# Routed experts on TensorE: 47 tiles of 128 token rows, against 32 whole tiles and 8 pairs of 64-row tiles

### What does this kernel compute?

```python
logits = jnp.einsum('bsd,de->bse', tensor, Wr) + br
probs = jax.nn.softmax(logits, axis=-1)
topv, topi = jax.lax.top_k(probs, NUM_SELECTED)          # 2 of 16 banks
gate = jnp.sum(jax.nn.one_hot(topi, NUM_BANKS) * topv[..., None], axis=-2)
h = jax.nn.relu(jnp.einsum('bsd,edh->bseh', tensor, W1) + b1)   # 128 -> 512
y = jnp.einsum('bseh,ehm->bsem', h, W2) + b2                    # 512 -> 128
out = jnp.einsum('bse,bsem->bsm', gate, y)
...
x = _layernorm(x + attention(x))      # x: (8, 256, 128)
x = _layernorm(x + out)
```

### What was edited?

The loop now takes 32 whole tiles and then eight steps of two tiles of 64 rows, which may belong to different banks. The tables hold 48 columns: 32 whole tiles and 16 halves. In a pair step the token rows of each half are the stationary operand and the bank's first weights move past them (`spread`), 256 columns at a time, each half on its own 64 columns of the array; ScalarE copies the result, TensorE transposes it back (`turn_spread`), VectorE adds the biases and ScalarE does the ReLU. The down matmuls also run on two halves. The transpose of a pair step's rows is issued a step earlier. The two weight tensors are packed as one, and the second half's weights are loaded again from DRAM, 0.5 MB a pair, into buffers that are free by then. In the dispatch, GpSimd clears 128x128 elements before each scatter from the third chunk on and waits for that. Six idle matmuls stand ahead of the second tables, and four, not nine, ahead of the loop. The gate diagonals start at step 8, not 12.

```diff
-Q = (TOK * K2 + E * (P - 1)) // P
+S = P // 2
+FULL = TOK * K2 // P
+Q = FULL + E // 2
+QC = FULL + E
...
-DIAG_FROM = 12
-IDLE = 9
+IDLE = (6, 4)
...
+        w_pair = [t[:, 2 * F * m:2 * F * (m + 1)] for t in
+                  (z_sb[:, :, :].rearrange("p t d -> p (t d)"), v_sb[:, :, :].rearrange("p t d -> p (t d)"),
+                   neg_l[:, :, :].rearrange("p s w -> p (s w)"), h_sb[:, :, :].rearrange("p t d -> p (t d)"))
+                  for m in range(2)]
...
+        def pair(q):
+
+            return known(q) and q >= FULL
+
+        def column(q, u):
+
+            return FULL + 2 * (q - FULL) + u
+
+        def halves(u):
+            return slice(S * u, S * (u + 1))
+
+        def loop(engine, step):
+
+            for q in range(QE):
+                step(q, q % DEPTH, q // DEPTH)
+            with engine.Fori(QE // DEPTH, FULL // DEPTH - 1) as i:
+                for k in range(DEPTH):
+                    step(DEPTH * i + k, k, i)
+            for q in range(FULL - DEPTH, Q):
+                step(q, q % DEPTH, q // DEPTH)
 
...
+            def load_pair(j):
+
+                e = sp.value_load(bank[0:1, column(FULL + j, 1):column(FULL + j, 1) + 1], min_val=0, max_val=E - 1)
+                sp.dma_start(w_pair[j], w12[:, bass.ds(e * (2 * F), 2 * F)]).then_inc(pair_in[j], 16)
...
-            with sp.Fori(QE // DEPTH, Q // DEPTH) as i:
-                for k in range(DEPTH):
-                    fetch(DEPTH * i + k, k)
-            for q in range(DEPTH * (Q // DEPTH), Q):
+            for q in range(QE, FULL):
                 fetch(q, q % DEPTH)
+                if (q - QE) % 3 == 0:
+                    load_pair((q - QE) // 3)
+            for q in range(FULL, Q):
+                at = [address(column(q, u)) for u in range(2)]
+                sp.wait_ge(xt_done, q - DEPTH + 1)
+                sp.wait_ge(dst_ready, q - DEPTH + 1)
+                for u in range(2):
+                    sp.dma_start(xg[halves(u), q % DEPTH, :],
+                                 x_rows[bass.ds(at[u], S), 0:W]).then_inc(x_in[q % DEPTH], 16)
...
+            def gather_spread(q):
+
+                j = q - FULL
+                act.wait_ge(spread_done, j + 1)
+                act.wait_ge(up_high, q)
+                nc.scalar.activation(spread_sb[:, :], ps_spread[:, :], ACT.Copy).then_inc(spread_copied, 1)
+
+            def relu_pair(q, k):
+                act.wait_ge(relu_dve, 2 * (q + 1))
+                pre = hid[:, k % 2, :, :]
+                nc.scalar.activation(pre, pre, ACT.Relu).then_inc(relu_act, 1)
...
+                if pair(q):
+                    if q + 1 < Q:
+                        gather_spread(q + 1)
+                    relu_pair(q, k)
+                else:
+                    relu_high(q, k)
+                    if pair(known(q) and q + 1):
+                        gather_spread(q + 1)
+                if not known(q) or q >= QE:
+                    nc.scalar.activation(diag[:, bass.ds(q - QE, 1), :].rearrange("p o d -> p (o d)"),
+                                         views["ident"], ACT.Copy, scale=g12[:, bass.ds(q - QE, 1)])
...
+                        if c >= SPACED_FROM:
+                            nc.gpsimd.memset(pad_rows[:, 0:D], 0.0).then_inc(spaced, 1)
+                            pool.wait_ge(spaced, k - K2 * CHUNKS[SPACED_FROM][0] + 1)
...
-                    nc.vector.scalar_tensor_tensor(hot[:, lo:hi], iota, offs[:, r, 1:2], from_q[:, lo:hi], ALU.is_lt,
-                                                   ALU.mult).then_inc(hot_ready, 1)
-                    link(nc.vector.tensor_tensor(lead[:, r:r + 1], offs[:, r, 0:1], done[:, :], ALU.subtract))
-                    nc.vector.tensor_tensor(last_row[:, :], cnt[:, r:r + 1], views["end_row"][0:E, :], ALU.add)
+
+
+                    nc.vector.tensor_scalar(half_at[:, 0:1], ntl[:, 1:2], float(P), None, ALU.mult)
+                    link(nc.vector.tensor_copy(offs[:, r, :], ps_table[r][0:E, 0:4]))
+                    nc.vector.tensor_scalar(twice[:, :], offs[:, r, 3:4], 2.0, -float(FULL - QE), ALU.mult, ALU.add)
+                    nc.vector.tensor_scalar(from_q[:, lo:hi], iota, offs[:, r, 0:1], None, ALU.is_ge)
+                    nc.vector.tensor_tensor(lead[:, r:r + 1], offs[:, r, 0:1], done[:, :], ALU.subtract)
+                    link(nc.vector.scalar_tensor_tensor(half_at[:, 1:2], half_at[:, 0:1], views["first_row"][0:E, :],
+                                                        rest[:, 2:3], ALU.add, ALU.mult))
+                    nc.vector.scalar_tensor_tensor(place[:, :], twice[:, :], offs[:, r, 3:4], offs[:, r, 2:3], ALU.max,
+                                                   ALU.add)
+                    nc.vector.scalar_tensor_tensor(full_hot[:, lo:hi], iota, offs[:, r, 1:2], from_q[:, lo:hi],
+                                                   ALU.is_lt, ALU.mult)
                     link(nc.vector.scalar_tensor_tensor(base_row[:, r:r + 1], lead[:, r:r + 1], -float(P),
                                                         views["first_row"][0:E, :], ALU.mult, ALU.add))
+                    at = views["place"][0:E, lo:hi]
+                    nc.vector.tensor_scalar(half_hot[:, 0, lo:hi], at, place[:, :], rest[:, 2:3], ALU.is_equal, ALU.mult)
+                    nc.vector.tensor_scalar(half_hot[:, 1, lo:hi], at, place[:, :], half_at[:, 1:2], ALU.is_equal,
+                                            ALU.mult)
+                    link(nc.vector.scalar_tensor_tensor(want[:, 0, lo:hi], views["tile_rows"][0:E, lo:hi],
+                                                        base_row[:, r:r + 1], full_hot[:, lo:hi], ALU.add, ALU.mult))
+                    nc.vector.tensor_tensor(hot[:, lo:hi], full_hot[:, lo:hi], half_hot[:, 0, lo:hi],
+                                            ALU.add).then_inc(hot_ready, 1)
...
+                if pair(q):
+                    dve.wait_ge((up_low, up_high)[c], q + 1)
+                    at = column(q, 0)
+                    nc.vector.tensor_tensor(
+                        hid[:, k % 2, 2 * c:2 * c + 2, :].rearrange("p c (u t) -> p c u t", u=2),
+                        ps_h[c][:, 0:2 * P].rearrange("p (c u t) -> p c u t", c=2, u=2),
+                        by_q[:, 2 * c:2 * c + 2, at:at + 2].unsqueeze(3).to_broadcast([P, 2, 2, S]),
+                        ALU.add).then_inc(relu_dve, 1)
...
+                if pair(q):
+                    for u, e in enumerate(banks):
+                        ins = nc.vector.tensor_tensor(yo[halves(u), k, :], ps_y[k % 2][halves(u), 0:D],
+                                                      b2_sb[halves(u), bass.ds(e * D, D)], ALU.add)
+                    ins.then_inc(yo_ready, 1)
...
+                if known(q) and FULL < q + 3 < Q:
+                    copy_xt(q + 3, k + 3)
...
-            rows(0); offsets(1); tables(1); rows(1)
+            rows(0); offsets(1); idle(IDLE[0]); tables(1); rows(1)
...
+            def spread(q, k):
+
+                j = q - FULL
+                pe.reg_load(held_up, bank[0:1, column(q, 0):column(q, 0) + 1])
+                e = pe.snap(held_up, min_val=0, max_val=E - 1)
+                pe.wait_ge(xt_copied, q + 1)
+                pe.wait_ge(pair_in[j], 16)
+                if j:
+                    pe.wait_ge(spread_copied, j)
+                for m in range(2):
+                    cols = slice(2 * P * m, 2 * P * (m + 1))
+                    nc.tensor.matmul(ps_spread[halves(0), cols], xt[:, k % 2, halves(0)],
+                                     w_sb[:, bass.ds(e * (2 * F) + 2 * P * m, 2 * P)], start=True, stop=True)
+                    ins = nc.tensor.matmul(ps_spread[halves(1), cols], xt[:, k % 2, halves(1)], w_pair[j][:, cols],
+                                           start=True, stop=True, tile_position=(0, S))
+                ins.then_inc(spread_done, 1)
+
+            def turn_spread(q, k):
+
+                pe.wait_ge(spread_copied, q - FULL + 1)
+                pe.wait_ge(relu_dve, 2 * q)
+                if not pair(q - 1):
+                    pe.wait_ge(relu_act, q)
+                for c in range(FC):
+                    ins = nc.tensor.transpose(ps_h[c // 2][:, (c % 2) * P:(c % 2 + 1) * P],
+                                              spread_sb[:, c * P:(c + 1) * P], ident)
+                    if c % 2:
+                        ins.then_inc((up_low, up_high)[c // 2], 1)
+
             def down(q, k):
                 e = pe.snap(held[k % 2], min_val=0, max_val=E - 1)
                 pe.wait_ge(relu_dve, 2 * (q + 1))
+                rows = halves(0) if pair(q) else slice(0, P)
                 for c in range(FC):
-                    if c == FC // 2:
+                    if c == (0 if pair(q) else FC // 2):
                         pe.wait_ge(relu_act, q + 1)
-                    ins = nc.tensor.matmul(ps_y[k % 2][:, 0:D], hid[:, k % 2, c, :],
-                                           w2_sb[:, bass.ds(e * F + c * P, P)], start=c == 0, stop=c == FC - 1)
```

(97 more changed lines are left out.)

155 lines of the change are left out of this document (81 added, 74 removed).

### Where does the old version spend its time?

One profiled execution on the slowest core, in us unless ns is written; L12 is line 12 of the kernel. 1 busy time (PEld: TensorE's weight loads), 2 busy tenths in 40 slices (PEclk: granted clock), 3 DMA queues, 4 the chain that ended last, 5 costly groups with the idle time before them and its releaser, 6 DMA issues.

```text
span 190.9 us, 4928 instructions
## 1 busy us (share of the span) xinstructions
PE 162.9 (85%) x1128; PEld 140.4 (74%) x1129; DVE 107.6 (56%) x548; ACT 103.2 (54%) x278; POOL 91.1 (48%) x101
## 2 busy tenths in 40 slices
PE   0998959998447667799999999999999999996960
PEld 0436429773336667699999999999999999963860
DVE  0234788857676742466666666566666666620473
ACT  2264386353442303265657777777777787540273
POOL 5059420663687778434555455545454555560000
PEclk9999985555555555799999999999999999999996
DMA  5799999981122224122222221222122112005813
GB/s 149 182 336 246 384 431 424 410 345 55 41 84 82 69 86 133 62 66 65 70 60 64 60 58 38 60 75 63 38 76 69 58 52 80 0 6 144 322 56 137
DMA packets 16381, 25.00 MB, mean 131 GB/s; under 512 B 2752, under 2 KB 12104, under 8 KB 15216
## 3 DMA queue, kind: packets, MB, share of 16 engines
q1 hardware_dynamic: 13040, 19.36, 30.9%
q0 software_dynamic: 3040, 5.26, 8.1%
q10 hardware_dynamic: 288, 0.23, 0.4%
HBM read 17.48 MB, written 8.34 MB: 135 GB/s over the span
## 4 chain that ended last, share of the span: by engine, by line
PE 66%; DVE 8%; DMA 8%; issue 5%; POOL 5%; ACT 3%; SPq 1%; POOLq 0%; DVEq 0%; ACTq 0%
PE bank L1115 23%; PE bank L1127 22%; PE bank L1018 4%; PE bank L1103 3%; DMA con<-consts 3%; POOL h_beta L523 3%; DMA w_sb<-y_rows 2%; PE bank L1134 2%; POOL leaky L516 2%; DMA ht_sb<-h_t 2%; ACT h_beta L484 2%; PE bank L985 2%; PE bank L1075 2%; PE bank L994 2%; PE bank L1007 2%
## 5 line engine op out<-in xcount | busy, mean ns | idle before, releaser
L547 POOL DMA_INDIRECT y_rows<-yo,dst x47 | 46.2, 983 | 46.3 <-DVE yo L813 46.0
L1115 PE MATMUL bank<-xt,w_now 128*128 128x128 f32 x376 | 50.8, 278 | 0.6 <-DVE xt L797 0.5
L1127 PE MATMUL bank<-w_sb,hid 128*128 x376 | 49.5, 275 | 0.0
L1115 PEld LDWEIGHTS bank<-xt,w_now 128*128 128x128 f32 x376 | 46.0, 193 | 1.5 <-DVE xt L797 0.9
L1127 PEld LDWEIGHTS bank<-w_sb,hid 128*128 128x128 f32 x376 | 45.7, 192 | 0.0
L448 ACT ACTIVATE hid<-bank,by_q 128x128 f32<-128x128 f32 x94 | 29.4, 364 | 27.6 <-PE bank L1115 27.5
L536 POOL DMA_INDIRECT x_rows<-x_rows,slot x32 | 31.5, 984 | 20.5 <-DVE slot L700 11.7
L803 DVE TENSOR_SCALAR hid<-bank,by_q 128x128 f32<-128x128 f32 x94 | 30.2, 346 | 2.3 <-PE bank L1115 1.6
L813 DVE TENSOR_TENSOR yo<-bank,b_sb 128x128 f32<-128x128 f32 x47 | 13.7, 291 | 31.5 <-PE bank L1127 31.4
L443 ACT ACTIVATE w_now<-w_sb 128x512 f32 x47 | 29.4, 628 | 1.9 <-issue 1.6
L797 DVE COPY xt<-bank 128x128 f32<-128x128 f32 x47 | 13.3, 283 | 5.1 <-PE bank L1103 4.2
(11 more groups left out here) (150 smaller groups left out, 210.0 us busy)
## 6 DMA issues: line engine op xcount, KB each, us to landing
w_sb<-w SPq DMA_DIRECT2D x8, 1024.0 KB, 13.7
xg<-x_rows SPq DMA_DIRECT2D x47, 65.0 KB, 1.8
w_sb<-y_rows SPq DMA_DIRECT2D x3, 512.0 KB, 6.0
x_rows<-pad_rows SPq DMA_DIRECT2D x1, 1040.0 KB, 7.8
ht_sb<-h_t SPq DMA_DIRECT2D x4, 256.0 KB, 4.1
h_sb<-h SPq DMA_DIRECT2D x4, 256.0 KB, 5.4
b_sb<-b SPq DMA_DIRECT2D x1, 1024.0 KB, 24.3
out<-h_beta SPq DMA_DIRECT2D x3, 256.0 KB, 2.0
```

The source lines that it names most:

```text
L547: nc.gpsimd.indirect_dma_start(y_rows[:, :], bass.IndirectOffsetOnAxis(ap=dst[:, q:q + 1], axis=0), yo[:, q % DEPTH, :], None, bounds_chec ...
L1115: ins = nc.tensor.matmul(ps_h[half][:, (c % 2) * P:(c % 2 + 1) * P], w1_now[:, k % 2, c * P:(c + 1) * P], xt[:, k % 2, :], start=True, sto ...
L1127: ins = nc.tensor.matmul(ps_y[k % 2][:, 0:D], hid[:, k % 2, c, :], w2_sb[:, bass.ds(e * F + c * P, P)], start=c == 0, stop=c == FC - 1)
```

### How long did it take before?

| | before |
|---|---|
| time, median of 3 | 192.2 us |
| profiled execution | 192.78 us, span 190.9 us |
| PE busy | 162.9 us (85%) |
| DVE, ACT, POOL busy | 107.6, 103.2, 91.1 us |
| chain that ended last | PE 66%, DVE 8%, DMA 8%, issue 5%, POOL 5% |
| POOL scatter of token rows, L536 | 32, mean 984 ns, one every 1.27 us |
| POOL memset of 128x130 f32, L503 | 211 ns |
| ACT: weight copy L443, two ReLUs L448, gate diagonal L466 | 628, 2 x 364, 399 ns |
| DVE: ReLU L803, bias add L813, copy L797 | 346, 291, 283 ns |

### Faster or slower?

New time over old: 0.9757, so faster.

The changed kernel took 187.79 us, the median of ten runs (186.11 to 189.65), against 192.26 us (190.87 to 192.75) for the kernel before: a ratio of 0.9757 with a 95% interval of 0.9715 to 0.9799. Repeated in another job it took 188.87 us against 191.7, ratio 0.9867 (0.9809 to 0.9925). The ratios leave out the runs that lay over 1.5% above the fastest of their kernel, the medians don't. It is faster in both jobs, by 4.5 and by 2.8 us of the medians, though the second gain, 1.3%, is a small one.

A forecast was written before the change was run, and what follows sets the result against it. TensorE was taken to bound the loop. From 192.2 us, 8.7 less in the loop, zero for the head and 0.3 more at the last scatter gave 183.8 us; predicted 184.0, range 180.8 to 188.5.

The forecast's parts named there:

- two 64-column halves run side by side: In the pair steps: halves counted as concurrent on TensorE, spread matmuls 1.0 us and down matmuls 0.95 us.
- The way to the slower side: In pair steps: f32 halves run one after the other, step 4.05 us, kernel 196.6 us; slower by over 1% given 0.07.
- The length of a pair step: In the loop on TensorE: transpose, spread, transposes back and down matmuls take 2.45 us, eight such steps 19.6 us.
- The forecast gain in the loop: Whole loop: 32 whole-tile steps and eight pair steps take 80.1 us instead of 88.8, 8.7 us less.
- The end of the loop: At the last scatter: it waits for two bias adds, which adds 0.3 us.
- VectorE and ScalarE stay below TensorE: In a pair step: VectorE's work of about 2 us and ScalarE's 0.63 + 0.63 + 0.40 stay below 2.45 us.
- The head: Before the loop: later first fetch and longer table chain against fewer idle matmuls and perhaps an earlier clock, counted as zero.
- the first fetch: Before the loop: clearing ahead of 16 scatters moves it from 70.46 to about 75 us, landing at about 77.
- the clock, which the forecast hoped to see up sooner: Before the loop: TensorE is busy earlier, so the clock may rise sooner; no separate size given.

### Why was the prediction right, and where a term was too small?

**The main cause.** The kernel got faster because 15 whole-tile steps of 1.89 us on a TensorE that never idles, 28.4 us, became eight pair steps of 2.88 us, 23.0 us. From the 33rd transpose to the last scatter the kernel before took 33.13 us and the changed one 28.62, and 27.99 in a second execution. Between the fourth and the 33rd transpose, where both run whole tiles, the two took 55.61 and 55.83 us. The end of the kernel follows the last scatter by the same 20.3 us in both.

**That two 64-column halves run side by side: right.** The step is only cheap with the overlap. In the trace the second half's matmuls start 0.01 us after the first's, and a couple of 256-column passes takes 0.21 us. With each half's matmuls issued as a block a part of the overlap was lost, the step grew from 2.88 to 3.38 us and the stretch from the fourth transpose to the last scatter from 84.45 to 88.45, eight times the 0.5 us. Four grouped matmuls of the attention, which took 0.64 us together in the trace of the kernel before, were a fair guide. The way to the slower side, halves strictly one after the other, didn't come about even then.

**The length of a pair step, forecast as 2.45 us: too small, and this is the term that missed.** The sum took each group of matmuls at its pace in a long run of its kind. It put at nothing that the engine changes between 128-column and 64-column matmuls four times a step, and that each change costs 0.15 us. With the transpose moved next to the other transposes two of the four went and a steady step took 2.59 us. Four changes are 0.6 us; the groups themselves were set 0.17 too high; eight steps at 0.43 us over the forecast are 3.4 us. The forecast gain in the loop was 8.7 us, the trace shows 4.5.

**The end of the loop, forecast as +0.3 us for a second bias add ahead of the last scatter: too small, and for another reason.** The bias adds cost nothing there, since the last down matmuls start 2.61 us ahead of the last scatter, and about 2.7 before. But in the last pair step nothing is left to run while VectorE adds and ScalarE applies the ReLU, and TensorE waits 0.8 us. 28.4 - 23.0 - 0.8 is 4.6 us, and 4.5 was measured. The agreement is partly luck. In that execution TensorE also waited 0.32 us for the rows of the third pair, a term that the forecast didn't have; in others with the same loop it waited 0 to 1.02 us for them, and the stretch took 27.99 to 29.33 us.

**That VectorE and ScalarE stay below TensorE: right in the steady steps,** because the transposes are issued early. With them issued at the start of their own step, TensorE waited 0.51 us for VectorE's copy in the steady pair steps and a step took 3.17 us. The kernel took 189.57 us where the kernel before took 191.49.

**The head, counted as zero: near in size, but not in its parts.** The forecast put the first fetch at about 75 us; it went out at 72.86 and, in a second execution, 74.33, against 70.46 before. It hardly set the first transpose, which waited 0.22 us for its rows in the second execution and not at all in the first; without the clearing of the buffer ahead of the scatters the fetch left at 70.02 us and the first transpose, behind the tables, stood at 76.36. The fewer idle matmuls brought the first transpose forward by 1.9 us, but the clock, which the forecast hoped to see up sooner, rose about 1.8 us later (80.3 against 78.5), and the fourth transpose gained 0.5 us. Even that is not a gain of the change: the work ahead of the second tables ended 0.9 us earlier in this execution and no earlier in the second. From the start of those tables to the fourth transpose it took 14.22 us before and 14.64 and 14.92 with the change, 0.4 to 0.7 us more. With nine idle matmuls put back ahead of the loop, and the six early ones taken out, the kernel took 189.4 us against 188.87, a difference inside the spread of the runs.

**The time.** 187.79 us lies in the range of 180.8 to 188.5, near its upper edge, and 3.8 us over the 184.0 named as likeliest; the 188.87 us of the second job lies just outside. The direction and the mechanism held, the gain was about half of what the sum said, and it was the width of the range that took that in.

**What stays open.** With the changed head the clock rose for the loop anywhere between about 79 and 83 us, and with nine idle matmuls right ahead of the loop at 78.5 and 79. This moves the whole kernel by a microsecond or two, more than the single parts of the change at the head. The early rise isn't sure either: six idle matmuls ahead of the second tables were followed by full clock from 70 or 71 us in three profiled executions, and in four others, all in one job, the granted clock stayed at 0.50 through 72 us. From the start of the second tables to the fourth transpose the three took 14.64 to 14.95 us, the four 15.90 to 16.81, and the one with nine idle matmuls right ahead of the loop and none before 15.83. What decides the early rise no run shows. Whether the transpose placed ahead of the spread matmuls makes the whole kernel faster is open too: 186.98 us against 188.87, but with waits of 0.87 us in the first pair steps that took back what its steady steps saved. And whether the clearing changes the whole time could not be told from four runs that spread over 4 us.

### What carries over to other kernels?

When small tiles are packed side by side into the array, price the changes between packed and unpacked matmuls along with the matmuls, 0.15 us each here, and order a step so that all of one kind stand together, as far as the data are there in time: here that saved 0.3 us a steady step, and waits in the first pair steps used it up in the profiled execution. A forecast that adds groups at their steady pace misses exactly these seams and the bare chain at the end of the loop. A lead-in that is shortened pays only if the clock doesn't come back later for it.

### What did the runs show that I had not expected?

- TensorE overlapped the two halves even when the program had one half's matmuls ahead of all of the other's: the second half's down matmuls began 0.49 us after the first half's (148.90 against 148.41), past three passes that stood ahead of them, and 256-column matmuls in blocks of two overlapped in full.
- The clock can be lost again just ahead of the work it is wanted for: 1.00 from about 70 us on, after six idle matmuls, half clock again by 74 us after a pause of 1.59 us, and full again only at about 80 us. In four other executions with the same six idle matmuls it was not up before the loop at all, and the way from the second tables to the fourth transpose was 1 to 2 us longer.
- The same kernel gained 4.5 us in one job and 2.8 in another, while its loop took 84.45 and 83.82 us in the one profiled execution of each. So the loop doesn't explain the difference; the fourth transpose came at 81.32 and 82.51 us, and 0.9 of these 1.2 us lay ahead of the second tables.
